# A graph layer with edge counts: five longer pieces of the count product a half in place of eleven

## The chip, the cores and the metric

The kernel runs on one core of one Trainium2 chip. The metric is the device time of one launch in microseconds; a lower time is better.

## The reference

A graph layer with 6250 nodes (`x`, 128 features), 206250 edges sorted by their target `dst`, and edge features of 128 columns, all f32:

```python
h = x @ W_node.T + b_node
e = edge_attr_128 @ W_edge.T + b_edge
msg = (h[src] + e) @ W_msg.T + b_msg
s = segment_sum(msg, dst, 6250)
deg = segment_sum(1, dst, 6250)
out = layernorm(x + s / max(deg, 1)[:, None])
```

Since all of it up to the division is linear, the kernel sums edge features by target, sums node features by target, and multiplies by the joined weights afterwards.

## The kernel before

**The two sums.** Edge features are read in 101 blocks of 2048 edges (1 MB each, three slots). For a block, `sum_windows` (line 659) multiplies them on TensorE with one-hots of the target inside small windows into `win_ps`, ScalarE copies that to `win_sb` (line 1407), `place_windows` (line 666) multiplies it with a placement matrix, and VectorE adds the result into the running sums `sums_e` (`add_sums`, line 909).

The sum of node features needs no gather: for a group of 250 nodes TensorE makes a matrix of counts (how many edges come from each source node to each target) and multiplies it with `x`. 23 groups are done this way, one a round. A round has five slots of five fills. In a fill, `count_fill` (line 764) makes the counts of ten target nodes into one of three `count_ps` banks by five small bf16 matmuls of one-hots (`row_hot`, `key_hot`), which VectorE makes for a whole slot at once (`make_hots`, line 919, two buffers). ScalarE moves each bank to `counts` in SBUF (`move_bank`, line 1499; fill 12 of a round is split between the two halves, lines 1491 and 1496). Fills 0 to 12 fill the first half (125 nodes), fills 12 to 24 the second. `apply_counts` (line 777) multiplies a half, 49 blocks of 128 source nodes, with `x_parts`: one fp32r matmul of 256 columns a block, accumulated in `x_ps`. Nine blocks of edges take their x rows by a gather instead (`x_gathered`, POOL, line 600); these add a second window item in the fourth slot of nine rounds (5, 6, 8, 10, 12, 13, 15, 17 and 19).

**The order of the work** is written out by hand for each engine, in program order, with semaphores between them. TensorE's loop over the slots (lines 798 to 837) is: the windows of this slot, then for each fill f of the slot count_fill, the pieces of apply_counts, and at certain f placement (f = 1), the turn of the next round's keys (f = 2 of the fourth slot), the finish of a group (f = 3). The windows mostly stand in the third and fifth slot, two items each. A half is applied in 11 pieces of 4 or 5 blocks: the first half behind fills 14 to 24 of its own round, the second behind fills 1 to 11 of the next one. The last round's second half follows in one go behind the loop (line 842).

**The waits** that matter: a fill waits until the bank of three fills ago is moved (`bank_moved`); the first piece of a half waits for the move that completes that half; ScalarE's move of fill 0 waits until the first half of the round before is applied, and the second part of the split move until the second half is (`x_mm`). `make_hots(g + 1)` waits on VectorE until all fills of slot g - 1 are done (`bank_filled`); the first slot's also for the spread keys. `sum_windows` waits for the one-hot, the edges, and the adds of the items up to two before (`added`). VectorE's order in a slot is: one-hots of the next slot, scale and message of a finished group, adds of this slot's windows, placement and one-hots of windows, then keys of the next round. POOL's gathers are released by the number of fills done, SP's edge loads by windows done (`l1_done`).

Of the kernel before, what the change touches and what calls it, by code (L numbers as in the profile page):

```python
# [30 lines left out]
FILLS = 5  # L31
ROUND_FILLS = SEGS * FILLS
SPLIT = ROUND_FILLS // 2
PIECES = 11
XCHUNK = 4

G0 = 7
FIRST = 27
# [16 lines left out]
def gnn_layer(nc, x, src, dst, edge_attr, w_node, b_node, w_edge, b_edge, w_msg, b_msg, out):  # L55
# [26 lines left out]
    TAIL = E - JOB_K[0] * 33 - 175  # L82
    XCHUNKS = -(-XB // XCHUNK)
    assert JOB_N[0] + PB * JOB_K[0] == N and PB * JOB_K[1] == N0 and N % NB == 0 and NEAR_HIGH[0] * 2 + NEAR_HIGH[1] <= NEAR_L
# [15 lines left out]
    for u in range(SLOTS):  # L100
        m, s = divmod(u - LEAD, SEGS)
# [57 lines left out]
    with ExitStack() as ctx:  # L159
# [281 lines left out]
        def chunk(c):  # L441
            return slice(c * XCHUNK, min((c + 1) * XCHUNK, XB))

# [177 lines left out]
        def _(pe):  # L621
            def count_blocks(k):
                pe.wait_ge(before_ready, k + 1)
                for j in range(TILES):
                    mm = pe.matmul(x_ps[0][0:PB, k:k + 1], before_hot[k][0:NS, j, :], ones_bf[0:NS, 0:1], start=(j == 0), stop=(j == TILES - 1))  # L625
                mm.then_inc(counted, 1)
# [18 lines left out]
            def sum_windows(v):  # L645
                t, k = item_of[v]
                hot, bank = onehot[:, t % ONEHOT_SLOTS, :, :], win_ps[v % 2]
                pe.wait_ge(onehot_ready, t + 1)
                if v >= 2:
                    pe.wait_ge(win_copied, v - 1)  # L650
                    pe.wait_ge(added, v - 1)
                if k is None:
                    pe.wait_ge(edge_in[t % EDGE_SLOTS], 16 * (t // EDGE_SLOTS + 1))
                else:
                    pe.wait_ge(rows_in, 16 * TILES * (k + 1))
                for j in range(J):
                    for q in range(Q):
                        rows = edges[:, t % EDGE_SLOTS, q * J + j, :] if k is None else x_gathered[:, q * J + j, :]
                        mm = pe.matmul(bank[q * W:(q + 1) * W, 0:D], hot[:, q * J + j, :], rows, start=(j == 0), stop=(j == J - 1))  # L659
                mm.then_inc(l1_done, 1)  # L660

            def place_windows(v):
                t, k = item_of[v]
                pe.wait_ge(win_copied, v + 1)
                pe.wait_ge(place_ready, t + 1)
                pe.matmul(l2_ps[v % 2], win_sb[:, v % 2, :], place[:, t % 2, :], start=True, stop=True).then_inc(l2_done, 1)  # L666

            def turn_weights():
                pe.wait_ge(small_in, 96)
                pe.transpose(x_ps[1][:, 0:D], weights[:, 2, :], ident[:, :]).then_inc(wm_turned, 1)  # L670
# [8 lines left out]
            def turn_x(c):  # L679
                if c == 0:  # L680
                    pe.wait_ge(weights_ready, 1)
                pe.wait_ge(x_in[0], 16)
                if c * XCHUNK + XCHUNK > 21:
                    pe.wait_ge(x_in[1], 32)
                if c >= 1:
                    pe.wait_ge(xt_ready, c)
                for b in range(XB)[chunk(c)]:
                    j = b - c * XCHUNK
                    mm = pe.transpose(x_ps[1][:, j * D:(j + 1) * D], x_raw[:, b, 0:D], ident[:, :])
                mm.then_inc(x_turned, 1)  # L690

            def make_x(c):
# [7 lines left out]
                for b in blocks:  # L700
                    j = b - c * XCHUNK
                    mm = pe.matmul(bank[:, j * D:(j + 1) * D], x_raw[:, b, D:2 * D], w_both[:, 0, :], start=False, stop=(b == blocks[-1]))  # L702
# [8 lines left out]
            def x_step(i):  # L711
                if i < XCHUNKS:
                    turn_x(i)
                if 0 <= i - 1 < XCHUNKS:
                    make_x(i - 1)
                if 0 <= i - 2 < XCHUNKS:
                    take_high(i - 2)
# [50 lines left out]
            def apply_counts(m, h, piece):  # L768
                if piece == 0:
                    pe.wait_ge(bank_moved, m * ROUND_FILLS + (SPLIT + 1 if h == 0 else ROUND_FILLS))  # L770
                    if m == 0 and h == 0:
                        pe.wait_ge(x_lo_ready, XCHUNKS)
                        pe.wait_ge(count_taken, NEAR + JOBS)
                    if m >= 2 and h == 0:
                        pe.wait_ge(x_taken, m - 1)
                for b in range(XB * piece // PIECES, XB * (piece + 1) // PIECES):
                    mm = pe.matmul(x_ps[m % 2][0:PB, h * 2 * D:(h + 1) * 2 * D], counts[h][:, b, :],  # L777
                                   x_parts[:, b, :, :].rearrange("p k d -> p (k d)"), start=(b == 0), stop=(b == XB - 1))
                if piece == PIECES - 1:
                    mm.then_inc(x_mm, 1)  # L780
# [16 lines left out]
            for u in range(SLOTS):  # L797
                g = u - LEAD
                for v in items_at[u]:
                    sum_windows(v)  # L800
                if u < LEAD:
                    t = blocks_at[u][0]
                    place_windows(u)
                    if t == 0:
                        pe.wait_ge(count_taken, 2)
                        count_blocks(2)
                        turn_weights()
                        make_weights()
                    if t == 1:
                        turn_keys(0)  # L810
                    for i in X_STEPS[t]:
                        x_step(i)
                    continue
                m, s = divmod(g, SEGS)
                for f in range(FILLS):
                    count_fill(g, f)
                    at = s * FILLS + f
                    if m > 0 and 1 <= at <= PIECES:
                        apply_counts(m - 1, 1, at - 1)
                    if at >= ROUND_FILLS - PIECES:  # L820
                        apply_counts(m, 0, at - ROUND_FILLS + PIECES)
                    for v in items_at[u] if f == 1 else []:
                        place_windows(v)
                    if f == 2 and s == 3 and m + 1 < ROUNDS:
                        turn_keys(m + 1)
                    if f == 1 and g in (0, 1):
                        pe.wait_ge(count_taken, NEAR + g)
                        count_blocks(NEAR + g)
                    if f == 3 and u in finish_at:
                        finish_group(finish_at[u])  # L830
                    if f == 1 and g == SLOTS_B:
                        turn_slots(0)
                    if f == 3 and g == SLOTS_A:
                        turn_slots(1)
                    if f == 1 and g == DEGREES:
                        turn_degrees()
# [4 lines left out]
            finish_group(GROUPS - 2)  # L841
            for piece in range(PIECES):
                apply_counts(ROUNDS - 1, 1, piece)
# [770 lines left out]
```

## Time and profile before

| | |
|---|---|
| median of 3 runs | 768.63 us (766.46 to 770.36) |
| the profiled execution | 770.88 us, span 769.1 us, mean granted clock 0.974 |
| busy share of the span | PE 88%, weight loads 78%, VectorE 79%, ScalarE 60%, POOL 35% |
| HBM | 168 GB/s over the span |

The span is the time from the first to the last instruction; the launch adds a little. PE and PEld are TensorE's matmuls and its weight loads, which overlap; DVE is VectorE, ACT ScalarE, POOL GpSimd, SP the queue of plain DMAs. Matmuls are pipelined, so the duration of one (0.3 us, say) is longer than the distance between two. In the rows a group of instructions has its count behind an x, and in brackets stands how long the engine idled before it and what released it ("issue" is nothing that the profile shows).

### The profile page before, as it was taken

The page shows a single profiled execution, that of the slowest core. Times are in us where ns is not written, and L with a number is a line of the kernel's source. Part 1 is how long each engine was busy: PE and PEld are TensorE (multiplying, and loading weights), DVE is VectorE, ACT ScalarE, POOL GpSimd, SP SyncE. Part 2 cuts the span into 40 slices and gives each one's busy share as a digit, 9 for nine tenths or more (in the row PEclk, how much of TensorE's full clock was granted, in tenths as well). Part 3 has the DMA queues.
Part 4 walks back from the last instruction along what each step waited for, and adds up shares of the span by engine and source line. Part 5 has one row for each costly group of instructions (what it writes and reads, how often), then busy time and mean ns, then how long its engine had stood idle before and what let it go on. Part 6 is the DMA issues. An engine that isn't in the chain of part 4 may idle for free.

```text
span 769.1 us, 22839 instructions
## 1 busy us (share of the span) xinstructions
PE 677.2 (88%) x9327; PEld 601.9 (78%) x9327; DVE 609.5 (79%) x1156; ACT 458.8 (60%) x952; POOL 270.0 (35%) x196
## 2 busy tenths in 40 slices
PE   3699758697988897999999999898999999998995
PEld 3466647686977886898898898697898898898895
DVE  6721667786899986889888987787898998998982
ACT  3035437874855664676576666565666666666772
POOL 2201220020044374653663744645455365300000
PEclk9999787999999999999999999999999999999998
DMA  6812382334546466475477348455566557555400
GB/s 187 270 55 71 107 197 85 112 134 146 189 154 227 155 212 198 143 260 196 155 236 226 121 142 285 168 200 170 197 224 198 205 186 255 191 164 198 138 14 18
DMA packets 81511, 130.58 MB, mean 170 GB/s; under 512 B 12100, under 2 KB 25126, under 8 KB 81303
## 3 DMA queue, kind: packets, MB, share of 16 engines
q1 hardware_dynamic: 73230, 115.79, 45.0%
q0 software_dynamic: 7200, 12.39, 5.6%
q8 instruction: 77, 1.26, 0.7%
q10 hardware_dynamic: 974, 0.90, 0.5%
q14 instruction: 30, 0.25, 0.1%
HBM read 125.80 MB, written 3.23 MB: 168 GB/s over the span
## 4 chain that ended last, share of the span: by engine, by line
PE 50%; DVE 8%; issue 4%; DMA 2%; ACT 1%; POOL 1%; DVEq 0%; POOLq 0%; ACTq 0%
PE x_ps L777 26%; PE count_ps L764 11%; PE win_ps L659 10%; DVE key_hot L919 2%; PE win_ps L666 2%; DVE row_hot L919 2%; DMA x_gathered<-in_x_dram,x_index 2%; POOL x_gathered L600 1%; PE misc_ps L789 1%; DVE onehot L885 1%; ACT counts L1491 1%; ACT counts L1496 0%; DVE y L970 0%; DVE sums_e L909 0%; DVEq L896 0%
## 5 line engine op out<-in xcount | busy, mean ns | idle before, releaser
L777 PE MATMUL x_ps<-x_parts,counts 128*125 128x256 f32 x2254 | 392.6, 302 | 10.5 <-ACT counts L1496 10.3
L1499 ACT CAST counts<-count_ps 128x490 fp32r<-128x490 f32 x552 | 320.7, 604 | 121.2 <-PE count_ps L764 113.6
L777 PEld LDWEIGHTS x_ps<-x_parts,counts 128*125 128x125 f32 x2254 | 300.8, 189 | 14.1 <-ACT counts L1496 13.6
L600 POOL DMA_INDIRECT x_gathered<-in_x_dram,x_index x144 | 214.7, 1491 | 232.7 <-PE count_ps L764 219.1
L764 PE MATMUL count_ps<-key_hot,row_hot 125*128 125x98 bf16 x2875 | 217.9, 210 | 20.6 <-ACT counts L1499 12.4
L919 DVE TENSOR_TENSOR row_hot<-iota_bf,row 125x3200 bf16<-125x3200 bf16 x115 | 209.2, 1819 | 17.2 <-PE count_ps L764 8.3
L764 PEld LDWEIGHTS count_ps<-key_hot,row_hot 125*128 125x128 bf16 x2875 | 150.4, 99 | 52.8 <-ACT counts L1499 14.2
L919 DVE TENSOR_TENSOR key_hot<-iota_bf,key 125x2500 bf16<-125x2500 bf16 x115 | 167.2, 1454 | 0.0
L659 PE MATMUL win_ps<-edges,onehot 128*32 128x128 f32 x3232 | 116.2, 282 | 17.5 <-issue 8.2
L659 PEld LDWEIGHTS win_ps<-edges,onehot 128*32 128x32 f32 x3232 | 91.1, 113 | 35.1 <-issue 28.3
L909 DVE TENSOR_TENSOR sums_e<-sums_e,win_ps 128x128 f32 x110 | 31.7, 288 | 109.2 <-PE win_ps L666 73.8
L1407 ACT COPY win_sb<-win_ps 128x128 f32<-128x128 f32 x110 | 28.9, 265 | 91.6 <-PE win_ps L659 73.1
L579 POOL DMA_INDIRECT win_src<-in_src_dram,clipped_int x23 | 37.7, 1639 | 116.1 <-DVEq L1087 98.2
L885 DVE TENSOR_TENSOR onehot<-iota_bf,rel_col 128x512 f32<-128x512 bf16 x101 | 65.7, 686 | 0.0
L666 PE MATMUL win_ps<-place,win_sb 128*128 128x128 f32 x220 | 35.9, 284 | 3.5 <-ACT win_sb L1407 3.5
L666 PEld LDWEIGHTS win_ps<-place,win_sb 128*128 128x128 f32 x220 | 30.3, 195 | 5.7 <-ACT win_sb L1407 5.7
L891 DVE TENSOR_SCALAR place<-iota_f,pos 128x128 f32<-128x128 f32 x101 | 25.0, 288 | 0.0
L625 PE MATMUL x_ps<-ones_bf,region 101*125 101x1 bf16 x80 | 8.4, 235 | 18.1 <-DVE region L1011 18.1
L702 PEld LDWEIGHTS count_ps<-w_both,x_raw 128*128 128x128 f32 x98 | 15.2, 235 | 11.5 <-issue 11.3
L1518 ACT ACTIVATE y<-y,shift,rstd 125x128 f32<-125x128 f32 x50 | 22.4, 510 | 2.0 <-DVE shift L1006 2.0
L625 PEld LDWEIGHTS x_ps<-ones_bf,region 101*125 101x125 bf16 x80 | 8.1, 209 | 18.8 <-DVE region L1011 10.2
L1460 ACT CAST x_parts<-count_ps 128x512 fp32r<-128x512 f32 (+1 forms) x13 | 7.3, 561 | 24.4 <-PE count_ps L702 24.4
(204 smaller groups left out, 440.1 us busy)
## 6 DMA issues: line engine op xcount, KB each, us to landing
edges<-in_edge_attr_dram SPq DMA_DIRECT2D x101, 1024.0 KB
resid<-in_x_dram SPq DMA_DIRECT2D x25, 125.0 KB
out_dram<-y SPq DMA_DIRECT2D x25, 125.0 KB
x_gathered<-in_x_dram,x_index POOLq DMA_INDIRECT x144
region<-in_dst_dram ACTq DMA_DIRECT2D x1, 768.0 KB
win_src<-in_src_dram,clipped_int POOLq DMA_INDIRECT x23
x_index<-in_src_dram SPq DMA_DIRECT2D x9, 8.0 KB, 6.3
region<-in_L_gnn_W_node_dram SPq DMA_DIRECT2D x1, 64.0 KB
```

The source lines that it names most:

```text
L579: pool.indirect_dma_start(out=win_src[:, m % 3, :], out_offset=None, in_=src.rearrange("(r e) -> r e", e=WE), in_offset=bass.IndirectOffse ...
L600: pool.indirect_dma_start(out=x_gathered[:, i, :], out_offset=None, in_=x[:, :], in_offset=bass.IndirectOffsetOnAxis(ap=x_index[:, k, i:i ...
L659: mm = pe.matmul(bank[q * W:(q + 1) * W, 0:D], hot[:, q * J + j, :], rows, start=(j == 0), stop=(j == J - 1))
L666: pe.matmul(l2_ps[v % 2], win_sb[:, v % 2, :], place[:, t % 2, :], start=True, stop=True).then_inc(l2_done, 1)
L764: mm = pe.matmul(count_ps[fill % COUNT_BANKS][:, k * KEYS:(k + 1) * KEYS], row_hot[0:WE, g % 2, f * FILL + k, :], key_hot[0:WE, g % 2, f * ...
L777: mm = pe.matmul(x_ps[m % 2][0:PB, h * 2 * D:(h + 1) * 2 * D], counts[h][:, b, :], x_parts[:, b, :, :].rearrange("p k d -> p (k d)"), star ...
L885: dve.tensor_tensor(onehot[:, t % ONEHOT_SLOTS, :, :], iota_bf[:, 0:W].rearrange("p (a w) -> p a w", a=1).to_broadcast([P, TILES, W]), rel ...
L891: dve.tensor_scalar(place[:, t % 2, :], iota_f[:, :], pos[:, sup_of[t]:sup_of[t] + 1], None, ALU.is_equal).then_inc(place_ready, 1)
L909: dve.tensor_tensor(to, to, l2_ps[v % 2], ALU.add).then_inc(added, 1)
L919: ins = dve.tensor_tensor(hot[0:WE, g % 2, :, :].rearrange("p w (a b) -> p w a b", b=4), iota_bf[0:WE, 0:width].rearrange("p (c a b) -> p ...
L1407: act.copy(win_sb[:, v % 2, :], win_ps[v % 2][:, 0:D]).then_inc(win_copied, 1)
L1499: ins = act.copy(counts[h][:, :, at - h * PB:at - h * PB + FILL * 2], nodes)
```

## The change

Each half is applied in five pieces of 9 or 10 blocks, behind fills 2, 4, 6, 8 and 10 of the next round (second half) and behind fills 15, 17, 19, 21 and 23 of its own (first half).

```diff
-PIECES = 11
+PIECES = 5
 XCHUNK = 4
+LATER_AT = (2, 4, 6, 8, 10)
+FIRST_AT = (15, 17, 19, 21, 23)
...
                     at = s * FILLS + f
-                    if m > 0 and 1 <= at <= PIECES:
-                        apply_counts(m - 1, 1, at - 1)
-                    if at >= ROUND_FILLS - PIECES:
-                        apply_counts(m, 0, at - ROUND_FILLS + PIECES)
+                    if m > 0 and at in LATER_AT:
+                        apply_counts(m - 1, 1, LATER_AT.index(at))
+                    if at in FIRST_AT:
+                        apply_counts(m, 0, FIRST_AT.index(at))
```

## Rows read from the trace of the kernel before

**Rows 1.** The page, part 1: busy us, share of the span, instructions.
```profile
PE 677.2 (88%) x9327; PEld 601.9 (78%) x9327; DVE 609.5 (79%) x1156; ACT 458.8 (60%) x952; POOL 270.0 (35%) x196
```
**Rows 2.** The page, costliest groups: busy us, mean ns | idle before, releaser.
```profile
L777 PE MATMUL x_ps<-x_parts,counts 128*125 128x256 f32 x2254 | 392.6, 302 | 10.5 <-ACT counts L1496 10.3
...
L777 PEld LDWEIGHTS x_ps<-x_parts,counts 128*125 128x125 f32 x2254 | 300.8, 189 | 14.1 <-ACT counts L1496 13.6
...
L764 PE MATMUL count_ps<-key_hot,row_hot 125*128 125x98 bf16 x2875 | 217.9, 210 | 20.6 <-ACT counts L1499 12.4
```
**Rows 3.** Timeline, TensorE's fills and blocks: start us, duration us, what.
```profile
400.65 0.40 PE L764 MATMUL count_ps<-key_hot,row_hot 125*128 125x98 bf16 x5
...
403.99 0.40 PE L764 MATMUL count_ps<-key_hot,row_hot 125*128 125x98 bf16 x5
...
409.47 0.83 PE L764 MATMUL count_ps<-key_hot,row_hot 125*128 125x98 bf16 x15
...
754.02 5.86 PEld L777 LDWEIGHTS x_ps<-x_parts,counts 128*125 128x125 f32 x49
```
**Rows 4.** Timeline of round 10, placements, VectorE's adds and the x windows.
```profile
393.82 0.60 PE L666 MATMUL win_ps<-place,win_sb 128*128 128x128 f32 x4
...
394.35 0.29 DVE L909 TENSOR_TENSOR sums_e<-sums_e,win_ps 128x128 f32 x1 [0.85 <-PE win_ps L666]
...
410.97 0.29 DVE L909 TENSOR_TENSOR sums_e<-sums_e,win_ps 128x128 f32 x1 [0.65 <-issue]
...
411.52 1.08 PE L659 MATMUL win_ps<-edges,onehot 128*32 128x128 f32 x32 [0.17 <-issue]
...
421.69 0.61 PE L666 MATMUL win_ps<-place,win_sb 128*128 128x128 f32 x4
...
422.21 0.29 DVE L909 TENSOR_TENSOR sums_e<-sums_e,win_ps 128x128 f32 x1 [0.62 <-PE win_ps L666]
```
**Rows 5.** Stretches of round 10: us, busy us of PE, PEld, DVE, ACT, POOL, clock, DMA share, GB/s.
```profile
394.35:411.26 16.91, 16.52 (x230) 15.12 (x228) 15.51 (x29) 11.24 (x23) 7.91 (x6) 1.00 0.60 199
411.52:421.69 10.17, 10.17 (x201) 9.48 (x202) 9.47 (x13) 6.62 (x16) 3.30 (x2) 1.00 0.81 253
```
**Rows 6.** Timeline of round 10, ScalarE's moves and what follows them.
```profile
401.08 0.60 ACT L1499 CAST counts<-count_ps 128x490 fp32r<-128x490 f32 x1 [0.17 <-PE count_ps L764]
...
410.17 0.39 ACT L1496 CAST counts<-count_ps 128x245 fp32r<-128x245 f32 x1
...
410.61 0.53 PEld L777 LDWEIGHTS x_ps<-x_parts,counts 128*125 128x125 f32 x4 [0.46 <-ACT counts L1496]
```
**Rows 7.** Timeline of round 9 (no x windows), and F15 of round 11.
```profile
366.98 0.61 PE L666 MATMUL win_ps<-place,win_sb 128*128 128x128 f32 x4
...
384.11 0.29 DVE L909 TENSOR_TENSOR sums_e<-sums_e,win_ps 128x128 f32 x1 [0.80 <-PE win_ps L666]
...
390.30 1.82 DVE L919 TENSOR_TENSOR row_hot<-iota_bf,row 125x3200 bf16<-125x3200 bf16 x1 [0.38 <-ACT key L1480]
...
437.79 0.39 PE L764 MATMUL count_ps<-key_hot,row_hot 125*128 125x98 bf16 x5 [0.23 <-DVE key_hot L919]
```
**Rows 8.** Waits over the span: us in total, times, longest us.
```profile
PE count_ps L764 <- ACT counts L1499: 12.4, 9, 4.0
...
PE x_ps L777 <- ACT counts L1496: 10.3, 22, 1.9
...
PE win_ps L659 <- DMA x_gathered<-in_x_dram,x_index: 2.2, 2, 1.6
```
**Rows 9.** Stretches around two stalls of TensorE, columns as in rows 5.
```profile
434.50:436.80 2.30, 0.76 (x16) 0.61 (x15) 2.30 (x3) 0.77 (x4) 2.00 (x2) 1.00 0.10 29
438.26:441.67 3.41, 3.41 (x23) 3.21 (x23) 2.85 (x2) 2.32 (x5) 2.80 (x3) 0.50 0.31 90
298.30:301.70 3.40, 1.75 (x36) 1.34 (x36) 3.10 (x6) 2.44 (x7) 0.38 (x1) 1.00 0.97 328
301.70:305.10 3.40, 1.89 (x43) 1.67 (x44) 1.89 (x2) 0.92 (x3) 0.00 (x0) 1.00 0.78 248
```

## The prediction

> **What bounds the kernel now.** I call the 25 bank fills of a round F0 to F24, one product of `counts` with `x_parts` a block (49 a half, 98 a round), and a row of blocks without another instruction between them a run. I read the page's first part, then the costliest groups, the timeline of round 10 and of round 9, the table by stretches, the waits and the granted clock. By the page TensorE is busy 88% of the span and VectorE 79% [rows 1]; the change touches two of TensorE's largest groups [rows 2]. So the first question is what TensorE pays for a run, and the second is whether TensorE's time is what a round takes.
>
> The price of a run. From F5 to F9 of round 10 pass 403.99 - 400.65 = 3.34 us [rows 3], in which lie four fills and pieces of 5, 4, 5 and 4 blocks. Fifteen count matmuls in one go last 0.83 us; less one duration of 0.21, over 14, that is 0.044 us each, 0.22 a fill. Forty-nine weight loads in one go last 5.86 us; less one of 0.19, over 48, that is 0.118 us a block [rows 2, 3]. 4 x 0.22 + 18 x 0.118 = 3.00, so each run costs (3.34 - 3.00) / 4 = 0.08 us beyond its blocks. The change has fewer runs, so here is a gain.
>
> Who sets a round. Nine rounds (5, 6, 8, 10, 12, 13, 15, 17, 19) have windows of gathered x in their fourth slot, ahead of F15; I call them x rounds. I cut round 10 at the placement in the fifth slot (line 666: 393.82 and 421.69 us) and at the x windows (411.52) [rows 4]. **Stretch A**, 393.82 to 411.52, is 17.70 us. VectorE, released by the placement, is busy for 15.51 of the 16.91 us from its add at 394.35 to the end of the add at 411.26 [rows 4, 5]; the rest is the 0.5 to 0.7 us ahead of its adds, where it waits for its own last add or for nothing that is shown. The x windows wait for that add (`added`, in sum_windows) and start right behind it, at 411.52. **Stretch B**, 411.52 to 421.69, is 10.17 us, and TensorE is busy for all of it [rows 5]. So an x round is VectorE's up to the x windows and TensorE's behind them. In a round without x windows no such meeting point lies in the middle: round 9 takes 393.82 - 366.98 = 26.84 us, and VectorE's gaps in it (0.80, 0.85 and 0.38 us) exceed those it has in any case (0.65, 0.62 and 0) by 0.15 + 0.23 + 0.38 = 0.76 us [rows 4, 7]. More than that TensorE cannot win there.
>
> A sentence by itself: the Trainium skill, Perfetto Trace Analysis, section Identifying the Most-Contended Engine, would judge TensorE not by its matmul share but by that of its weight loads, and other engines by their occupancy. That sets 78% against VectorE's 79%, and by it alone a saving on TensorE would be worth nothing (the second rival's result).
>
> **The change, part by part.** *Runs.* A round has 10 instead of 22; 12 x 0.08 = -0.96 us of TensorE's time. Blocks, fills, banks, semaphores and DMAs are as many as before.
>
> *F24, F0, F1, F2 without a run between them.* There are three banks, so F2 needs F24's bank moved. A fill's move starts 401.08 - 400.65 = 0.43 us after the fill [rows 3, 6] and lasts 0.60; TensorE goes on 0.05 us after a move's end (410.17 + 0.39 = 410.56 to 410.61) [rows 6]: 1.08 us. Three fills last 0.66. F2 waits 0.4 us, which nothing shows today. Behind it stand the first run of the second half and the finish of a group; nothing of VectorE's hangs on F2 itself.
>
> *F11 to F15 without a run.* Today the run at F14 waits for F12's move (0.46 us idle in front of its weight load [rows 6]; 22 such waits [rows 8]). The new run at F15 asks for the same move, and F15 needs the same bank; so the wait of some 0.4 stays in rounds without x windows. In x rounds the x windows stand ahead of F15 and cover it.
>
> *Release of counts.* ScalarE's F0 move waits for the first half's last block, now behind F23 and not F24, and the split move at F12 for the second half's, now behind F10 and not F11. Both are earlier: nothing.
>
> *Where blocks go.* Stretch B has today seven runs (15 to 21) with 31 blocks; with the change four (15, 17, 19, 21) with 39. That is 8 x 0.118 - 3 x 0.08 = +0.70 us. Stretch A loses the 8 blocks and nine runs (15 to 6), and the wait at F14, and gets the wait at F2: about -0.94 - 0.72 - 0.46 + 0.4 = -1.7 us of TensorE's time.
>
> *x rounds.* In A VectorE's path does not shorten, nor does it grow: its one-hots of the later slots are gated by F24, F4 and F9, which come after the placement with 1 block more and 1 run fewer (+0.04 us), 8 blocks and 4 runs fewer and the wait at F2 (-0.9), and as many blocks, 6 runs fewer and that wait (-0.1). TensorE's 1.7 us turn into idle time ahead of the x windows. B is TensorE's and grows: +0.70. VectorE can't absorb it, because its one-hots of the next round wait for the keys that TensorE turns after F17, behind 6 blocks more and a run fewer: 0.63 us later. Seven x rounds: 7 x 0.70 = +4.9. In the other two (6, 13) the x windows wait for gathered rows (2.2 us in two waits [rows 8]), whose loads POOL issues by fill counts that come 0 to 0.7 us earlier: 0 to +0.70, I take 0.35 each, +0.7. Round 11 has no windows in its third slot; its F15 waits for VectorE's key one-hot (0.23 us) [rows 7], so it too is VectorE's up to F15 and TensorE's behind it: +0.7.
>
> *Other rounds.* For 7, 9, 16 and 18 TensorE would win 0.96 - 0.4 = 0.56; VectorE leaves up to 0.76 in round 9, I put less in the others: -0.4 each, -1.6. In 14 and 20 a group is finished behind F18 and waits for keys that ScalarE spreads after F18's move; today 5 blocks fill that time, then none: the gain is eaten, 0. Round 21: 0. Round 22 and the tail are TensorE's: 14 runs fewer (-1.1), four blocks moved ahead (-0.5), the wait at F2 (+0.4) and one of 0.2 on F24's move ahead of the last half: -1.0. In rounds 0 to 4 TensorE already waits for moves (12.4 us in nine waits, up to 4.0 [rows 8]), for edges and for VectorE, which covers either sign: -1 to +2, I take +0.5.
>
> *Queues.* SP's edge loads wait for l1_done, which moves by under 1 us; resid loads and stores hang on the finishes. Nothing new is queued.
>
> Sum: 4.9 + 0.7 + 0.7 - 1.6 - 1.0 + 0.5 = **+4.2 us**. The profiled execution took 770.88 us (span 769.1), 2.25 above the median of 768.63; by its own time 775.1, against the median 772.8.
>
> **Rivals.** *TensorE alone sets the time.* Then each of some 18 rounds gives 0.96 - 0.4 and the x rounds the 0.46 at F14 besides: 18 x 0.56 + 9 x 0.46 = 14 us, 754.5. For it: 88%, and a full stretch B. Against it: the x windows start on VectorE's add. It decides if that add comes earlier, by over 0.7 us, than today.
>
> *VectorE sets all of it.* Its add at 422.21 shows a gap of 0.62 us, no longer than the 0.65 at 410.97, which waited for nothing shown [rows 4]; if it has slack there, the 0.70 is hidden and the plus of 6.3 falls away: -2.1, 766.5. Against it: the late turn of the keys.
>
> *The clock falls: slower.* Place: the 1.7 us of idle time ahead of the x windows. TensorE did 0.76 us of work in the 2.30 from 434.50, and from 438.26 the granted clock was 0.50 (1.2 GHz of 2.4) for 3.41 us [rows 9], at most 1.7 us lost. Against it: in 298.30 to 301.70 it worked 1.75 of 3.40 us, and the clock stayed at 1.00 in the stretch behind [rows 9]. If half of the ten rounds that idle more fall: 5 x 1.7 = +8.5 on top, 781. It decides from three such falls on. The Trainium skill, TensorE: Matmul & The Clock Gate, section A second HAM failure mode: psum-queue depth-cycling, tells of a kernel that cycled PSUM banks and idled so often between groups of matmuls that the clock swung between both levels; by that rule it is this rival's 781. The trace has one such fall and one stall without it, so it bears the rule out in part.
>
> **How the numbers follow.** About 0.5% (3.8 us, 764.8 to 772.5) is what a measurement of this kernel can tell from no change. The forecast has 0.51, and 772.8 stands at the upper bound: 0.31 of it slower, 0.19 same, 0.01 faster. TensorE alone: 0.12, faster. VectorE: 0.25, of which 0.21 same, 0.04 faster. The clock: 0.12, slower. Faster 0.17, same 0.40, slower 0.43. Likeliest is the forecast, with 768 to 777 as its own range (rounds 0 to 4, and 0.4 to 0.9 us for an x round). To hold 8 in 10 the range takes in VectorE's rival and most of a few clock falls: 766 to 780.
>
> **What would show it.** Right: in x rounds an idle stretch of 1.5 us or more on TensorE ahead of the x windows, ended by VectorE's add; B of some 10.9 us with 39 blocks; waits of 0.4 us on L1499 at F2; blocks 0.118 us apart inside runs of ten. Wrong: round 10 shorter than 27.6 us, x windows that start earlier after the placement than 17 us, or more stretches at clock 0.50 behind 185 us than the one of today.

## The result and the profile after

The changed kernel takes 778.41 us (median of 10 runs, 773.05 to 787.40), the kernel before 768.80 (10 runs, 765.51 to 770.92): a ratio of 1.0122, 95% interval 1.0083 to 1.0162. It is slower by about 9.6 us. (Ratios leave disturbed runs out, so they can differ a little from the quotient of two medians.) The profiled execution took 777.1 us with a span of 775.2 and a mean granted clock of 0.971. Line numbers are two higher than before.

First part 1 of the page, then the three groups of the page's part 5 that answer to [rows 2]:

```profile
PE 660.9 (85%) x9327; PEld 595.0 (77%) x9327; DVE 609.4 (79%) x1156; ACT 447.0 (58%) x952; POOL 253.8 (33%) x196
...
L779 PE MATMUL x_ps<-x_parts,counts 128*125 128x256 f32 x2254 | 327.9, 293 | 0.0
L779 PEld LDWEIGHTS x_ps<-x_parts,counts 128*125 128x125 f32 x2254 | 286.4, 190 | 0.1
...
L766 PE MATMUL count_ps<-key_hot,row_hot 125*128 125x98 bf16 x2875 | 193.4, 210 | 36.9 <-ACT counts L1501 18.1
```

TensorE is busy for 16.3 us less than in [rows 1], which fits the runs saved. Its time went into waits: the fills' idle time in front of them rose from 20.6 to 36.9 us, while the 10.5 us in front of the blocks went away. The waits, over the span (us in total, times, longest):

```profile
PEld count_ps L766 <- ACT counts L1501: 23.2, 31, 4.1
...
DVE row_hot L921 <- ACT key L1482: 13.3, 11, 3.4
...
PE win_ps L661 <- DVE sums_e L911: 9.1, 7, 2.0
...
PE misc_ps L791 <- issue: 5.2, 3, 1.8
...
PE win_ps L661 <- DMA x_gathered<-in_x_dram,x_index: 4.7, 2, 2.7
```

The third line is the forecast's idle stretch ahead of the x windows, in seven x rounds. The last answers to 2.2 us in [rows 8]. Round 10 by its timeline, beside [rows 3, 4, 6]:

```profile
366.51 0.61 PE L668 MATMUL win_ps<-place,win_sb 128*128 128x128 f32 x4
...
393.18 0.60 PE L668 MATMUL win_ps<-place,win_sb 128*128 128x128 f32 x4
...
396.40 0.25 PEld L766 LDWEIGHTS count_ps<-key_hot,row_hot 125*128 125x128 bf16 x5 [0.40 <-ACT counts L1501]
...
398.67 1.24 PEld L779 LDWEIGHTS x_ps<-x_parts,counts 128*125 128x125 f32 x10
...
410.30 0.29 DVE L911 TENSOR_TENSOR sums_e<-sums_e,win_ps 128x128 f32 x1 [0.65 <-issue]
...
410.85 1.08 PE L661 MATMUL win_ps<-edges,onehot 128*32 128x128 f32 x32 [1.35 <-DVE sums_e L911]
...
421.80 0.61 PE L668 MATMUL win_ps<-place,win_sb 128*128 128x128 f32 x4
```

Stretch A, from the placement to the x windows, is 410.85 - 393.18 = 17.67 us (17.70 before); the wait for F24's move at F2 (0.40) is in it and costs nothing. TensorE then idles 1.35 us until VectorE's add. Stretch B is 421.80 - 410.85 = 10.95 (10.17 before). The stretches that answer to [rows 5] (us, busy of PE, PEld, DVE, ACT, POOL, clock, DMA share, GB/s), and behind them the three stretches between 185 us and the tail at clock 0.50:

```profile
393.70:410.59 16.89, 15.24 (x222) 13.93 (x220) 15.49 (x29) 10.94 (x24) 5.69 (x6) 1.00 0.55 190
410.85:421.80 10.95, 10.95 (x208) 10.36 (x209) 9.47 (x13) 6.64 (x15) 2.74 (x3) 1.00 0.72 236
234.60:238.01 3.41, 3.10 (x22) 3.01 (x23) 2.18 (x9) 1.36 (x3) 0.94 (x1) 0.51 0.83 290
299.50:302.91 3.41, 3.41 (x42) 3.03 (x43) 1.45 (x2) 0.86 (x2) 0.00 (x0) 0.50 0.78 266
439.40:442.81 3.41, 3.41 (x29) 3.41 (x27) 1.82 (x2) 1.20 (x3) 2.33 (x2) 0.51 0.29 81
```

In A TensorE has 1.28 us less work than before and VectorE as much; in B TensorE is busy throughout, 0.78 us longer. Where the 6.1 us of span come from, round by round, from the starts of the placements in the fifth slot in both timelines (a round runs from one to the next; the loop starts at the first fill, 86.06 and 80.10 us):

| part | before, us | after, us | change | forecast |
|---|---|---|---|---|
| x rounds 8, 10, 15, 17, 19 | 141.01 | 144.71 | +3.70 | +3.5 |
| round 11 | 25.49 | 26.19 | +0.70 | +0.7 |
| rounds 5 and 6, 12 and 13 | 126.32 | 130.02 | +3.70 | +2.1 |
| rounds 7, 9, 16, 18 | 106.61 | 106.92 | +0.31 | -1.6 |
| rounds 14 and 20 | 55.85 | 57.04 | +1.19 | 0 |
| rounds 0 to 4 | 161.99 | 164.77 | +2.78 | +0.5 |
| round 21, round 22 and tail | 65.75 | 65.47 | -0.28 | -1.0 |
| start-up | 86.06 | 80.10 | -5.96 | none |

The start varies: it lies between 78.06 and 83.57 us in the twelve kernels below, which are the same up to there, so the kernel before happened to be profiled with a late one. Without it the loop and tail cost 12.1 us in these two executions. In rounds 0 to 4 the granted clock differs too (columns as above, before and after):

```profile
86.06:248.05 161.99, 128.13 (x1776) 116.21 (x1777) 132.24 (x285) 101.81 (x227) 31.92 (x19) 0.92 0.48 148
```

```profile
80.10:244.87 164.77, 127.31 (x1779) 117.43 (x1780) 132.79 (x285) 99.57 (x227) 31.59 (x20) 0.90 0.47 142
```

### The profile page after: what moved, and what is told of

Same layout as the page of the kernel before. It is cut to its first block, busy times and chain, and to the rows that moved or that the text cites. A ratio compares the mean times of both kernels' runs of the same rounds, so it can differ in the third digit from the quotient of the medians.

```text
span 775.2 us, 22839 instructions
## 1 busy us (share of the span) xinstructions
PE 660.9 (85%) x9327; PEld 595.0 (77%) x9327; DVE 609.4 (79%) x1156; ACT 447.0 (58%) x952; POOL 253.8 (33%) x196
## 4 chain that ended last, share of the span: by engine, by line
PE 38%; DVE 18%; issue 6%; DMA 2%; POOL 1%; ACT 1%; DVEq 1%; POOLq 0%
PE x_ps L779 19%; PE win_ps L661 8%; PE count_ps L766 8%; DVE key_hot L921 5%; DVE row_hot L921 5%; DMA x_gathered<-in_x_dram,x_index 2%; PE win_ps L668 2%; DVE onehot L887 2%; POOL x_gathered L602 1%; DVE sums_e L911 1%; DVE y L972 1%; PE misc_ps L791 1%; DVEq L898 1%; DVE stats L993 1%; ACT counts L1501 1%
## 5 line engine op out<-in xcount | busy, mean ns | idle before, releaser
L1501 ACT CAST counts<-count_ps 128x490 fp32r<-128x490 f32 x552 | 310.9, 608 | 160.0 <-PE count_ps L766 141.3
L779 PE MATMUL x_ps<-x_parts,counts 128*125 128x256 f32 x2254 | 327.9, 293 | 0.0
L779 PEld LDWEIGHTS x_ps<-x_parts,counts 128*125 128x125 f32 x2254 | 286.4, 190 | 0.1
L602 POOL DMA_INDIRECT x_gathered<-in_x_dram,x_index x144 | 198.4, 1378 | 259.8 <-PE count_ps L766 241.6
L921 DVE TENSOR_TENSOR row_hot<-iota_bf,row 125x3200 bf16<-125x3200 bf16 x115 | 209.3, 1820 | 29.6 <-ACT key L1482 13.3
L766 PE MATMUL count_ps<-key_hot,row_hot 125*128 125x98 bf16 x2875 | 193.4, 210 | 36.9 <-ACT counts L1501 18.1
L766 PEld LDWEIGHTS count_ps<-key_hot,row_hot 125*128 125x128 bf16 x2875 | 147.8, 99 | 64.6 <-ACT counts L1501 23.2
L704 PEld LDWEIGHTS count_ps<-w_both,x_raw 128*128 128x128 f32 x98 | 13.5, 213 | 10.7 <-issue 10.6
L791 PE MATMUL misc_ps<-w_both,sums_e 128*125 128x128 f32 x100 | 16.9, 289 | 5.2 <-issue 5.2
```

The costliest lines, as they stand in the source:

```text
L602: pool.indirect_dma_start(out=x_gathered[:, i, :], out_offset=None, in_=x[:, :], in_offset=bass.IndirectOffsetOnAxis(ap=x_index[:, k, i:i ...
L766: mm = pe.matmul(count_ps[fill % COUNT_BANKS][:, k * KEYS:(k + 1) * KEYS], row_hot[0:WE, g % 2, f * FILL + k, :], key_hot[0:WE, g % 2, f * ...
L921: ins = dve.tensor_tensor(hot[0:WE, g % 2, :, :].rearrange("p w (a b) -> p w a b", b=4), iota_bf[0:WE, 0:width].rearrange("p (c a b) -> p ...
L1501: ins = act.copy(counts[h][:, :, at - h * PB:at - h * PB + FILL * 2], nodes)
```

## The experiments

**The theories.** *M*: an x round is VectorE's up to the x windows and TensorE's behind them, so what costs is where the blocks stand. *S*: TensorE's own sum of blocks, runs and waits for ScalarE's moves sets all rounds. *W*: windows and other work directly behind a bare fill are slower. The groups ran on different chips; each is compared with the kernel before on its own chip (775.14 us for the first four, 769.03, 768.67 and 767.31 for the others). A trace of the kernel before was taken on the first chip alone, so its round times stand beside those of other chips. This is what the timelines gave in rounds 9 and 10:

| run | blocks/runs in B | ratio (95%) | round 9 | A of 10 | B of 10 |
|---|---|---|---|---|---|
| before | 31/7 | 1 | 26.84 | 17.70 | 10.17 |
| after | 39/4 | 1.0122 (1.0083 to 1.0162) | 26.67 | 17.67 | 10.95 |
| e1_later5 | 31/7 | 0.9948 (0.9910 to 0.9986) | 26.62 | 18.89 | 10.16 |
| e2_first5 | 39/4 | 1.0068 (1.0027 to 1.0109) | 26.72 | 17.63 | 10.95 |
| e3_shift | 30/3 | 0.9904 (0.9864 to 0.9944) | 26.91 | 18.65 | 9.80 |
| e4_odd | 39/4 | 1.0226 (1.0165 to 1.0288) | 25.92 | 18.17 | 10.95 |
| e5_light_before | 31/7 | 0.9753 (0.9711 to 0.9795) | 25.75 | 17.47 | 10.16 |
| e6_light_after | 39/4 | 0.9810 (0.9766 to 0.9855) | 25.82 | 16.32 | 10.95 |
| e7_keys_early | 39/4 | 1.0104 (1.0053 to 1.0155) | 26.73 | 17.71 | 10.93 |
| e8_behind9 | 38/7 | 1.0150 (1.0067 to 1.0233) | 26.98 | 17.73 | 11.01 |
| e9_load_after | 39/4 | 1.0114 (1.0074 to 1.0154) | 26.29 | 17.43 | 10.95 |
| e10_load_before | 31/7 | 0.9975 (0.9939 to 1.0010) | 26.34 | 17.55 | 10.16 |
| e11_placed | 30/3 | 0.9822 (0.9765 to 0.9878) | 24.60 | 18.12 | 10.04 |
| e12_before_keys_load | 31/7 | 0.9976 (0.9939 to 1.0012) | 26.36 | 17.68 | 10.15 |

**One half at a time.** Only the second half in five pieces, then only the first:

```diff
 LATER_AT = (2, 4, 6, 8, 10)
-FIRST_AT = (15, 17, 19, 21, 23)
+FIRST_AT = (14, 15, 16, 17, 18, 19, 20, 21, 22, 23, 24)
...
-LATER_AT = (2, 4, 6, 8, 10)
+LATER_AT = (1, 2, 3, 4, 5, 6, 7, 8, 9, 10, 11)
 FIRST_AT = (15, 17, 19, 21, 23)
```

> Second half in five pieces (behind F2, F4, F6, F8, F10), first half in eleven as before. Theory M (in x rounds VectorE sets the time up to the x windows and TensorE behind them; what costs is the 8 blocks that come to stand behind the x windows): the stretch behind the x windows is as before, 10.2 us, an x round 27.9, TensorE idle for about 1 us ahead of the x windows; total 3 us faster to 1 slower than before. Rival S (TensorE's sum sets the time, and the loss is the wait for ScalarE's moves where fills stand without a run between): six runs a round are saved and F2 has no new wait, so 5 to 11 us faster than before.

> First half in five pieces (behind F15, F17, F19, F21, F23), second half in eleven as before. Theory M: the 8 blocks move behind the x windows as in the full change, so x rounds take 28.6 and the total is 5 to 11 us slower than before, about the whole loss. Rival S: six runs saved against a new wait of 0.4 us behind F24 and the one at F15 in place of F14: 2 us faster to 3 slower than before.

The second half alone gave 773.16 us (ratio 0.9948: 4.0 us less than the kernel before on that chip), the first half alone 779.19 (1.0068: 5.3 more). By the totals the loss belongs to the first half, whose pieces stand behind the x windows: with it B is 10.95, without it 10.16. The first run's interval (7.0 to 1.1 us less) reaches into both theories; the second's (2.1 to 8.4 more) does too, and only its median fits M alone.

In the x rounds as a whole this pair does not show M. The idle second ahead of the x windows that M expected isn't there in the first run: in rounds 10, 17 and 19 its third-slot windows take 4.1 to 4.2 us (2.4 before), and A, now TensorE's, grows. Round 10, A (columns as above):

```profile
390.84:409.73 18.89, 17.49 (x236) 15.57 (x234) 16.24 (x33) 11.28 (x24) 12.93 (x6) 1.00 0.51 171
```

Rounds 8, 10, 15, 17 and 19 take 144.66 us together, no less than the 144.55 of the second run on the same chip. What the two traces differ by lies elsewhere, 5.3 us of it in rounds 0 to 4.

**Other places for the same five pieces.**

```diff
-FIRST_AT = (15, 17, 19, 21, 23)
+FIRST_AT = (14, 16, 18, 20, 23)
...
-LATER_AT = (2, 4, 6, 8, 10)
+LATER_AT = (1, 3, 5, 7, 9)
```

> Both halves in five pieces, the first half behind F14, F16, F18, F20 and F23: the same lengths of runs and the same fills without a run at the turn of the round, but one run of nine blocks stands ahead of the x windows again and the stretch behind them has 30 blocks in 3 runs (before: 31 in 7; the change: 39 in 4). Theory M: x rounds 27.4 to 27.9, total 4 us faster to 2 slower than before. Rival S: the waits at F2 and at F14 or F15 are as in the change, so 6 to 10 us slower than before.

> As the change, but the second half behind F1, F3, F5, F7 and F9, so that the windows of the third slot follow a run and not a fill (with the change they take 2.77 us in x rounds and 4.2 in others, 0.42 more than before). Theory M: x rounds stay at 28.6 us, since the time saved lies ahead of the x windows; rounds without x windows gain 0 to 0.4; total 5 to 10 us slower than before. Rival W (the slower windows are the loss): the 0.42 us come back in every round, total 0 to 3 us slower than before.

The first of the two (pieces of the first half one fill earlier) gave 769.33 us, by its ratio 7.4 less than before, better than either theory said: grouping as such isn't what costs. Its x rounds are not M's, though: rounds 8, 10, 17 and 19 take 28.4 us where 27.4 to 27.9 was expected, with A TensorE's (18.65 us in round 10) and no idle time ahead of the x windows. Where the 7.4 us lie stays open.

The second gave 793.35 us, by its ratio 17.5 us more, and all theories missed. W's gain did come in rounds 7, 9, 16 and 18: they take 104.43 us together (106.92 in the changed kernel), their windows 3.4 to 3.5 us in place of 4.2. But other rounds lose more, rounds 0 to 4 alone 5.7 us, and in the x rounds the trace shows why. TensorE arrives at the x windows earlier and waits longer for VectorE's add, 2.27 to 2.48 us in six x rounds (5, 8, 12, 15, 17, 19) where the changed kernel waits 1.30 to 2.01 in six; beside it the granted clock falls to its lower level (1.2 GHz) in four of these six (5, 8, 12, 19), in the changed kernel in none. The x windows of rounds 8 and 19 of this run, and two stretches of round 8 (columns as above):

```profile
366.77 1.08 PE L661 MATMUL win_ps<-edges,onehot 128*32 128x128 f32 x32 [2.27 <-DVE sums_e L911]
367.64 1.88 PE L661 MATMUL win_ps<-x_gathered,onehot 128*32 128x128 f32 x32
...
687.43 1.08 PE L661 MATMUL win_ps<-edges,onehot 128*32 128x128 f32 x32 [2.48 <-DVE sums_e L911]
```

```profile
364.45:366.75 2.30, 0.05 (x2) 0.01 (x1) 1.37 (x4) 2.00 (x5) 0.00 (x0) 1.00 0.98 346
367.44:370.85 3.41, 3.41 (x58) 3.03 (x50) 3.41 (x6) 1.13 (x3) 0.00 (x0) 0.55 1.03 336
```

The second x windows take 1.88 us instead of 1.08. Round 8 takes 30.52 us, round 17, with the same wait and no fall, 28.96. The mean granted clock is 0.951, that of the changed kernel 0.971. So the clock rival exists at its place. The length of the wait alone doesn't decide it: in round 15 of e7_keys_early and e9_load_after, below, the clock falls to 0.50 beside waits of 1.94 and 1.98 us, where the changed kernel's wait of 2.01 us passes without a fall. The x windows of round 15 in the changed kernel, in e7_keys_early and in e9_load_after, where the gathered half comes after the fall:

```profile
560.37 1.08 PE L661 MATMUL win_ps<-edges,onehot 128*32 128x128 f32 x32 [2.01 <-DVE sums_e L911]
```

```profile
561.40 1.94 PE L661 MATMUL win_ps<-edges,onehot 128*32 128x128 f32 x32 [1.94 <-DVE sums_e L911]
```

```profile
557.18 1.21 PE L661 MATMUL win_ps<-edges,onehot 128*32 128x128 f32 x32 [1.98 <-DVE sums_e L911]
558.36 1.93 PE L661 MATMUL win_ps<-x_gathered,onehot 128*32 128x128 f32 x32
```

**VectorE made lighter.** Both kernels with half of the comparison of row_hot left out from the third slot on:

```diff
-for hot, four, width in ((row_hot, row4, P), (key_hot, key4, KPAD)):
+for hot, four, width in ((row_hot, row4, P if g < 2 else P // 2), (key_hot, key4, KPAD)):
...
-    ins = dve.tensor_tensor(hot[0:WE, g % 2, :, :] ...
+    ins = dve.tensor_tensor(hot[0:WE, g % 2, :, 0:width] ...
```

> The kernel before, with VectorE made lighter: from the third slot on the one-hots of the rows are compared for half of their width only, the other half keeps what the first two slots left there, so the counts of those columns are not the reference's. VectorE has some 0.9 us less to do in a slot, 4.5 us in a round; TensorE's instructions are the same. Theory M (a round is VectorE's up to the x windows or up to the next one-hots, TensorE's behind them): the rounds fall to what TensorE takes, 24.5 to 26 us without x windows and 25.5 to 27 with them, 735 to 758 us in all. Theory S (TensorE's own sum of blocks, runs and waits for ScalarE's moves sets a round already): 762 to 772 us.

> The changed kernel, with the same part of VectorE's work left out as in the run of the lighter kernel before. Theory M: with VectorE off the path the 8 blocks behind the x windows cost nothing, and the twelve runs fewer show: 3 to 14 us faster than the lighter kernel before, that is 0.2 to 0.6 us a round. Theory S (what the change costs is TensorE's: waits for ScalarE's moves at F2 and F15): 3 to 10 us slower than the lighter kernel before.

748.71 and 753.09 us, 2.5% and 1.9% faster than the kernel before, so VectorE's work does hold both kernels; but the changed one is still 4.4 us slower than the other. By size that is S; by place it is M in the x rounds and open elsewhere. Round 10, A and B of the lighter kernel before (first fence) and of the lighter changed one:

```profile
376.07:393.54 17.47, 16.91 (x236) 15.46 (x234) 13.77 (x33) 11.41 (x24) 6.46 (x6) 1.00 0.61 202
393.54:403.70 10.16, 10.16 (x201) 9.47 (x201) 6.99 (x10) 6.84 (x16) 1.96 (x2) 1.00 0.79 263
```

```profile
380.40:396.72 16.32, 15.77 (x228) 14.46 (x226) 12.77 (x29) 9.68 (x21) 6.88 (x6) 1.00 0.56 185
396.72:407.67 10.95, 10.95 (x211) 10.36 (x209) 7.80 (x13) 7.78 (x19) 2.17 (x3) 1.00 0.86 285
```

With VectorE off the path A falls by 1.15 us and B grows by 0.79: the x round gains 0.36 us in place of losing 0.75. That is M in x rounds, and it shows that VectorE's add cost the changed kernel 17.67 - 16.32 = 1.35 us a round, but the kernel before only 17.70 - 17.47 = 0.23; there the two engines were nearly level. The rounds without x windows are no shorter with the change (25.75 and 25.82 in round 9) though VectorE is busy for only 19.39 of the 25.82 us: in these TensorE itself has no gain. In these two executions, whose spans are 5.7 us apart, the loss lies in rounds 1 and 2 (+1.8 by the placements), 5, 6, 12 and 13 (+4.6) and 14 and 20 (+1.0); rounds 8, 10, 15, 17 and 19 give 1.75 back. The waits at F2 that S names are there (1.45 and 1.50 us in rounds 6 and 13), but the lighter kernel before has a wait for a move of that size too (1.75 us at F7 of round 6). The larger change goes with POOL's gathers: the third-slot windows of rounds 6 and 13 of the lighter changed kernel take 8.7 us with four gathers starting inside, those of the lighter kernel before 2.7 and 2.1 us with none. Round 6 of the first:

```profile
277.11:285.79 8.68, 4.77 (x67) 2.67 (x65) 3.29 (x7) 1.04 (x3) 5.05 (x5) 0.86 0.20 53
```

Its mean granted clock is lower as well, 0.963 against 0.971 in the profiled executions. By an estimate from these two figures 0.008 of 750 us is 6 us where TensorE sets the time, so the clock could hold all of the 4.4 us; no run separates it.

**More blocks behind the x windows, without grouping.**

```diff
-PIECES = 5
+PIECES = (9, 11)
-LATER_AT = (2, 4, 6, 8, 10)
-FIRST_AT = (15, 17, 19, 21, 23)
+LATER_AT = (1, 2, 3, 4, 5, 6, 7, 8, 9, 10, 11)
+FIRST_AT = (15, 16, 17, 18, 19, 20, 21, 22, 23)
```

> Eleven pieces of the second half behind fills 1 to 11 as in the kernel before; the first half in nine pieces of 5 or 6 blocks behind fills 15 to 23. So 38 blocks in seven runs stand behind the x windows instead of 31 in seven, and hardly anything is grouped: 20 runs in a round instead of 22. Theory M: the stretch from the x windows to the placement grows by 7 x 0.118 = 0.83 us, an x round by 0.6 to 0.9, the rest stays: 5 to 9 us slower than the kernel before (1.006 to 1.012). Theory S: two runs fewer and a wait at F15 as before: -3 to +2 us.

778.35 us (1.0150). A is as before and B is longer by the seven blocks:

```profile
413.15 1.08 PE L661 MATMUL win_ps<-edges,onehot 128*32 128x128 f32 x32 [1.22 <-DVE sums_e L911]
...
424.16 0.60 PE L668 MATMUL win_ps<-place,win_sb 128*128 128x128 f32 x4
```

424.16 - 413.15 = 11.01 us, 0.84 more than 10.17, where 7 x 0.118 = 0.83 was expected. With nearly no grouping rounds 8, 10, 15, 17 and 19 take 145.14 us together (141.01 before, 144.71 with the change): what costs in an x round is the place of the blocks.

**Keys earlier.**

```diff
-if f == 2 and s == 3 and m + 1 < ROUNDS:
+if f == 0 and s == 3 and m + 1 < ROUNDS:
     turn_keys(m + 1)
...
-if f == 3 and s == 3 and m + 1 < ROUNDS:
+if f == 1 and s == 3 and m + 1 < ROUNDS:
     spread_keys(m + 1)
```

> The changed kernel, with the turn of the next round's keys behind F15 in place of F17, and ScalarE's spread of them behind the move of F16 in place of F18. Theory M: VectorE's wait for the keys (0.4 us in rounds without x windows, 0.8 with them) goes, and the finish behind F18 waits no longer for the keys in rounds 14 and 20; rounds 7, 9, 16 and 18 become 0.3 to 0.4 us shorter, 14 and 20 0.4 to 0.6, the x rounds 0 to 0.2 (their stretch behind the x windows stays TensorE's): 2 to 5 us faster than the changed kernel, that is about 1.006 to 1.010 of the kernel before. Theory S: the keys are no part of it, within 1 us of the changed kernel, 1.011 to 1.014.

776.64 us. The total decides nothing: its interval (1.0053 to 1.0155) holds the ranges of both theories, and the mean granted clock of the profiled execution is 0.954 (0.971 in the changed kernel). The wait for the keys falls from 13.3 us to 1.6, and that of the finishes from 5.2 to 1.0; rounds 14 and 20 shorten to 28.78 and 25.75 (29.59 and 27.45 in the changed kernel). But round 9 takes 26.73, no less. VectorE's wait only moved (two rows of the waits, and one of the timeline at the end of round 9):

```profile
DVE row_hot L921 <- ACT key L1482: 1.6, 1, 1.6
...
PE misc_ps L791 <- issue: 1.0, 1, 1.0
```

```profile
392.75 0.29 DVE L911 TENSOR_TENSOR sums_e<-sums_e,win_ps 128x128 f32 x1 [1.30 <-PE win_ps L668]
```

It now waits 1.30 us for the placement in place of 0.70. So M's reason for rounds 14 and 20 holds, and its reason for rounds 7, 9, 16 and 18 falls: there TensorE sets the time.

**TensorE's pauses in the third slot.** (Theory P: they come from POOL's gathers; theory Q: from TensorE's own instructions.) TensorE pauses inside the windows of the third slot, for nothing that the profile shows; the traces suggested POOL's gathers beside them. Round 9 of the changed kernel, where 64 windows last from 377.02 to the next fill at 381.20, and round 20, which has no gather:

```profile
377.41 0.95 POOL L602 DMA_INDIRECT x_gathered<-in_x_dram,x_index  x1 [0.31 <-PE count_ps L766]
378.66 0.95 POOL L602 DMA_INDIRECT x_gathered<-in_x_dram,x_index  x1 [0.30 <-issue]
...
379.40 0.17 PEld L661 LDWEIGHTS win_ps<-edges,onehot 128*32 128x32 f32 x5 [0.59 <-issue]
...
379.92 2.36 POOL L581 DMA_INDIRECT win_src<-in_src_dram,clipped_int  x1 [0.30 <-issue]
...
380.13 0.16 PEld L661 LDWEIGHTS win_ps<-edges,onehot 128*32 128x32 f32 x4 [0.57 <-issue]
...
692.84 1.95 PE L661 MATMUL win_ps<-edges,onehot 128*32 128x128 f32 x64
```

One of the gathers was moved away, in either kernel:

```diff
-pool_loads = sorted([(ROUND_FILLS * (m - 3) + 10, 0, m) ...
+pool_loads = sorted([(ROUND_FILLS * (m - 3) + 16, 0, m) ...
```

> The changed kernel, with POOL's load of the next source window (win_src) released by the sixteenth fill of a round in place of the tenth, so that it no longer lies beside the windows of the third slot. In both kernels those windows pause for 0.6 us at a time exactly in the rounds that have such a load (0 to 19), and not in rounds 20 and 21. Theory P (the pauses of TensorE come from that load): the third slot's windows take 1.9 to 2.1 us in place of 2.77 and 4.18; in rounds 7, 9, 16 and 18 TensorE wins 2.2 us and the round becomes 0.3 to 0.5 shorter, until VectorE sets it; x rounds stay, their gain turning into more waiting ahead of the x windows (then perhaps lower clock): 0 to 5 us faster than the changed kernel, 1.006 to 1.012 of the kernel before. Theory Q (the pauses come from TensorE's own place in its instructions): the windows stay at 2.77 and 4.18, and so does the time, 1.011 to 1.014.

> The kernel before with the same shift of the load of win_src from the tenth to the sixteenth fill. Theory P: the third slot's windows take 1.9 us in place of 2.36 and 3.75; VectorE keeps most of it, 0 to 4 us faster than the kernel before. Theory Q: the windows and the time as before, within 1 us.

778.33 us (1.0114) and 767.90 (0.9975): neither theory as it stood. In rounds 7, 9 and 18 of the changed kernel the windows take 3.5 us in place of 4.18, one pause of 0.6 less for one gather less, and the rounds are 0.3 to 0.5 us shorter in both kernels; two gathers of x rows still start beside the windows, and three pauses are left. In the x rounds win_src still comes beside them, and in rounds 10, 12, 17 and 19 of the changed kernel they take 3.0 to 3.1 us in place of 2.8. What the plain rounds gain does not show in the total: in this trace of the changed kernel the granted clock also fell in rounds 14, 15 and 20 (531, 558 and 701 us).

**A placement by what was learned, and its control.** Pieces of the first half at F14, F16, F18, F20 and F24, so that B has 30 blocks and a run stands between F24 and F0, with the two edits above; and the kernel before with these two edits alone.

```diff
-FIRST_AT = (15, 17, 19, 21, 23)
+FIRST_AT = (14, 16, 18, 20, 24)
```

> Five pieces a half with other places: the first half behind fills 14, 16, 18, 20 and 24 (three pieces, 29 or 30 blocks, between the x windows and the placement; a piece between F24 and F0), the second behind 2, 4, 6, 8 and 10; the keys turned behind F15, and win_src loaded from the sixteenth fill on. Theory M with TensorE's waits named by place: no wait at F2 (0.4 us less than in the run with the last piece at F23), 29 instead of 39 blocks behind the x windows, no wait for keys: rounds without x windows 26.0 to 26.5, x rounds 27.4 to 28.2, 4 to 10 us faster than the kernel before (0.987 to 0.995). Theory S (long stretches of fills without a piece cost more than the runs saved, wherever they stand): x rounds 28.4 and others 26.9 as with the last piece at F23, within 4 us of the kernel before.

> The kernel before, eleven pieces a half, with the same two other edits (keys turned behind F15, win_src from the sixteenth fill on). It shows what these two are worth without any grouping. Theory M: rounds 14 and 20, whose finish waits for the keys, become 0.5 to 1 us shorter, the others 0 to 0.4: 1 to 5 us faster than the kernel before, and 2 to 6 us slower than the five well placed pieces. Theory S: as fast as or faster than the five pieces.

753.83 us, 0.9822 of the kernel before: faster than both kernels. The control gives 764.66 (0.9976), no difference that can be told, so the grouping with these places is worth 10.8 us over it. The expectation missed where the gain lies. Rounds 8, 10, 17 and 19 take 27.85 to 28.19 us, hardly changed (A of round 10 is TensorE's now, 18.12). Rounds 7, 9 and 18 take 24.6, 1.4 below the lower end of the expectation. Round 9 as a stretch, and its third-slot windows:

```profile
361.18:385.78 24.60, 24.16 (x369) 22.62 (x367) 22.08 (x38) 16.88 (x36) 12.04 (x10) 1.00 0.64 211
```

```profile
371.09 0.95 POOL L602 DMA_INDIRECT x_gathered<-in_x_dram,x_index  x1 [2.57 <-PE count_ps L766]
...
371.57 1.69 PEld L661 LDWEIGHTS win_ps<-edges,onehot 128*32 128x32 f32 x64
371.57 1.96 PE L661 MATMUL win_ps<-edges,onehot 128*32 128x128 f32 x64
```

No gather starts inside the windows here and they run through in 1.9 us, 2.3 less than in the changed kernel; with the 0.4 of F2 that is more than the 2.07 by which round 9 is shorter. Why the gathers come at another time here stays open, and so does how the 10.8 us divide between the run behind F24 and the missing pauses. VectorE, from its add in one fifth slot to that in the next, needs 386.97 - 361.77 = 25.20 us in this round (26.66 in the changed kernel), and has no wait ahead of the second add:

```profile
361.77 0.29 DVE L911 TENSOR_TENSOR sums_e<-sums_e,win_ps 128x128 f32 x1 [0.92 <-PE win_ps L668]
...
386.97 0.28 DVE L911 TENSOR_TENSOR sums_e<-sums_e,win_ps 128x128 f32 x1
```

## Why the prediction came out as it did

The time was forecast at 772.8 against 768.63, slower by 4.2; it is slower by 9.6. The direction was right, and so was the mechanism in five of the seven x rounds; the step for the rounds without x windows failed, and several terms were too small. The forecast's own range, 768 to 777, misses the result. The stated one, 766 to 780, holds it because it was widened for the clock rival: that is in part luck.

*x rounds and round 11* (7 x 0.70, and 0.7): right in five of the seven and in round 11. A stayed 17.67, B grew by 0.78 where 0.70 was worked out, rounds 8, 10, 15, 17 and 19 lost 0.74 each, round 11 lost 0.70. Rounds 5 and 12 changed by -0.59 and +0.30; they are counted with their pairs below. By B's 0.78 and 8 blocks of 0.118 the three runs saved there were worth 0.16, or 0.055 each, where 0.08 was taken. TensorE idles 1.35 us ahead of the x windows; 1.5 or more was named. e8_behind9 shows the cause with the blocks alone, e6_light_after by taking VectorE away. The prediction read A as VectorE's by a full meeting; e5_light_before shows that TensorE stood only 0.23 us behind.

*Rounds 7, 9, 16 and 18* (-0.4 each): the step that failed. It took VectorE's gaps as the bound and gave TensorE a gain of 0.56. TensorE had none: besides the waits at F2 (0.4) its third-slot windows, now behind a fill instead of a run, take 4.18 us where they took 3.78 (378.14 to the fill at 381.92 before). The three gathers beside them, which follow the fill F9, start 0.39, 1.64 and 2.90 us into them where they started at -0.26, 0.99 and 2.24. 0.96 - 0.4 - 0.40 leaves a gain of 0.16, or a loss of 0.14 with 0.055 for a run; the rounds changed by +0.08 on average. And the bound was wrong as well: VectorE's waits of 0.7 us for a placement were counted as unavoidable, while in e11_placed VectorE does the same work in 25.20 us without the wait at the end. In e7_keys_early, where only the keys came earlier, that wait grew instead.

*Rounds 14 and 20* (0): mis-sized, +0.6 each. The finish behind F18 waits for the keys' spread, 1.8 us at most against 1.2 before; e7_keys_early removes it.

*The gather-limited pairs* (+1.05 each): mis-sized, +1.8 and +1.9. The step let the loads come up to 0.7 us earlier. They don't: from the gathered windows of round 5 to those of round 6 pass 303.21 - 268.12 = 35.09 us before and 299.49 - 264.25 = 35.24 after, from those of round 12 to those of round 13 34.01 and 35.14. TensorE's earlier arrival is waited away (2.65 and 2.09 us against 1.63 and 0.56). In round 6 the clock falls behind that wait. Why the second pair's rows come 1.1 us later stays open.

*Rounds 0 to 4* (+0.5): +2.8, above the bound of +2 that was named. Round 2 alone takes between 31.68 and 37.71 us over the fourteen traces, so one pair of executions can't size this term. The clock may be part of it: 0.92 before and 0.90 after, and 0.02 of 165 us, an estimate from these rows, is 3.3 us where TensorE sets the time. The prediction looked for falls of the clock behind 185 us alone; no run separates them here.

*Round 22 and the tail* (-1.0): -0.40, with round 21 at +0.12.

*The rivals.* TensorE alone: not here, though e11_placed came near what it promised (13.5 us faster, 14 named) with other places and two more edits. VectorE hiding the 0.70: no. The clock: the named sign came (three stretches at 0.50 behind 185 us instead of one), but behind waits of 2.92 us for a one-hot and 2.65 for gathered rows, not at the rival's place. There it came in e4_odd, with 2.3 us and more, and once each in e7_keys_early and e9_load_after, with 1.9 to 2.0 us. The Trainium skill, TensorE: Matmul & The Clock Gate, section A second HAM failure mode: psum-queue depth-cycling, says that frequent short idling between groups of matmuls makes the clock swing. The runs here bear that out in part: in the changed kernel six idle stretches of 1.30 to 2.01 us ahead of the x windows went by without a fall of the clock; in e4_odd it fell beside four of six of 2.27 to 2.48 us.

## What to carry to other kernels

Where two engines meet at one instruction in a loop, as in round 10 here, work moved from ahead of the meeting to behind it costs its full time, however much the move saves elsewhere; so count the work on each side before grouping it. A saving is found by where the pieces stand: the same five pieces a half gave 0.982 to 1.023 of the time (the best with two edits that alone gave 0.998). The best has a run between F24 and F0, and no gather starts inside its third-slot windows in the rounds without x windows; which of the two counts for more was not measured. The gap in front of an instruction that another engine releases isn't a floor of the waiting engine; take that away in a run before using it as a bound.

## What was not expected of the hardware

TensorE's weight loads pause for some 0.6 us at a time beside POOL's indirect gathers: 64 windows of the third slot take 1.89 us with no gather starting inside them (rounds 20 and 21 of the changed kernel, round 9 of e11_placed), 3.5 with two (e9_load_after), 3.78 with two and a third 0.26 us ahead of them (round 9 before) and 4.18 with three. In the fifth slots of the changed kernel the gathers mostly start 0.6 us and more ahead of the windows, which then take 1.89 us; but in rounds 5 and 12 one starts 0.5 us into them and they take 1.89 and 1.93. So a gather that starts inside the windows is not the whole condition, and what the pause is made of stays open. Also, the same kernel's median differs by chip: 775.14 us on the first and 767.31 to 769.03 in the later groups.
